# Spare matrix products of a constant tile in the light steps of an attention loop

**Profiler page.** The page is one execution under the profiler, slowest core; times in us unless marked ns, Lnnn a source line. Parts: engine busy times, 40 slices in busy tenths (PEclk is TensorE's granted clock), DMA queues, the critical chain, the costliest instruction groups (busy, mean ns, idle before and its releaser), DMA issues.

```text
span 1880.1 us, 40526 instructions
## 1 busy us (share of the span) xinstructions
PE 1644.0 (87%) x16216; PEld 1131.0 (60%) x16216; DVE 1694.6 (90%) x2665; ACT 1373.7 (73%) x1326; POOL 1450.3 (77%) x1190
## 2 busy tenths in 40 slices
PE   7997889888898888889888888888988888789998
PEld 6884666665566666655666666444455455468776
DVE  6869999999999999999999999999999999986665
ACT  2447889888888988887888888877778888732222
POOL 1442899988999988989989889899898799652232
PEclk9999999997699999977999999756589999889999
DMA  5668889997999799969897999798988998841231
GB/s 175 214 209 200 173 171 206 190 191 149 177 189 194 158 199 181 189 139 193 171 207 159 177 189 200 123 172 161 175 167 160 190 194 160 162 117 44 66 58 46
DMA packets 851527, 309.88 MB, mean 165 GB/s; under 512 B 784966, under 2 KB 813964, under 8 KB 851212
## 3 DMA queue, kind: packets, MB, share of 16 engines
q1 hardware_dynamic: 851340, 307.29, 79.4%
HBM read 74.26 MB, written 39.59 MB: 61 GB/s over the span
## 4 chain that ended last, share of the span: by engine, by line
DVE 44%; PE 22%; POOL 11%; DMA 8%; issue 7%; ACT 6%; SPq 1%; POOLq 0%; DVEq 0%; ACTq 0%
DVE S L1159 39%; POOL PT L1388 8%; DMA PP<-Pr 6%; PE PS L776 5%; ACT Pr L973 4%; PE PS L657 4%; PE PK L813 3%; PE PK L598 2%; PE PS L625 2%; PE PK L600 1%; PE PO L600 1%; PE PO L598 1%; POOL VV L1333 1%; PE PO L676 1%; DVE kam L1058 1%
## 5 line engine op out<-in xcount | busy, mean ns | idle before, releaser
L1159 DVE TENSOR_SCALAR_CACHE_REDUCE S<-PS,SQN 128x1536 f32<-128x1536 f32 (+1 forms) x768 | 1285.0, 1713 | 45.1 <-PE PS L657 37.5
L973 ACT ACTIVATE Pr<-S,MS 128x5888 uint8<-128x5888 f32 x200 | 1041.3, 5207 | 207.2 <-DVE MJ L1185 143.1
L1388 POOL CAST PT<-PP 128x1536 uint16<-128x1536 uint8 (+1 forms) x800 | 1100.7, 1420 | 112.0 <-DMA PP<-Pr 109.3
L657 PE MATMUL PS<-KT,QT 96*128 96x512 bf16 (+1 forms) x2496 | 711.7, 410 | 141.5 <-DVE S L1159 127.3
L676 PEld LDWEIGHTS PO<-VI,PT 128*128 128x128 f16 x9200 | 354.1, 99 | 226.0 <-issue 79.7
L657 PEld LDWEIGHTS PS<-KT,QT 96*128 96x128 bf16 (+1 forms) x2496 | 206.3, 104 | 354.4 <-issue 164.0
L676 PE MATMUL PO<-VI,PT 128*128 128x32 bf16 x9200 | 365.5, 180 | 11.4 <-ACT AO L923 8.0
L598 PE MATMUL PK<-WG,CT 128*128 128x128 f32 (+1 forms) x1288 | 217.9, 300 | 46.1 <-ACT VV L839 38.8
L600 PE MATMUL PK<-CT,WG 128*128 128x128 f32 (+1 forms) x1288 | 213.2, 294 | 0.0
L598 PEld LDWEIGHTS PK<-WG,CT 128*128 128x128 f32 (+1 forms) x1288 | 171.8, 197 | 52.4 <-issue 51.2
L600 PEld LDWEIGHTS PK<-CT,WG 128*128 128x128 f32 x1288 | 168.5, 194 | 1.7 <-issue 0.6
(11 more groups left out here) (149 smaller groups left out, 1501.6 us busy)
## 6 DMA issues: line engine op xcount, KB each, us to landing
CT<-ctxt SPq DMA_DIRECT2D x180, 256.0 KB, 3.2
k_rows<-KS SPq DMA_DIRECT2D x44, 512.0 KB, 4.1
q_rows<-QS SPq DMA_DIRECT2D x13, 512.0 KB, 4.2
W13F<-w13T SPq DMA_DIRECT2D x12, 352.0 KB, 3.7
PP<-Pr SPq DMA_TRANSPOSE x200, 5.9
XT<-x SPq DMA_DIRECT2D x12, 256.0 KB, 3.3
XR<-x SPq DMA_DIRECT2D x12, 256.0 KB, 3.4
base_rows<-XO SPq DMA_DIRECT2D x12, 256.0 KB, 3.4
```

Of the source, the lines that this page charges most:

```text
L657: last = pe.matmul(PS[n % 2][p0:p0 + r, f:f + w], QT[h % 3][0:PARTS * HD, q0:q0 + r], KT[h % 3][0:PARTS * HD, c * CHUNK + f:c * CHUNK + f ...
L973: act.activation(Pr[i % 2].rearrange("p t q b -> p t b q"), S[i % 2].rearrange("p (t b q) -> p t b q", b=2, q=P), ACT.Exp, bias=MS[:, i % ...
L1159: v.tensor_scalar(S[i % 2][:, c * CHUNK:c * CHUNK + CW[c]], PS[n % 2][:, 0:CW[c]], neg_step, None, ALU.mult, ALU.min, accum_out=MN[:, i % ...
L1388: gp.tensor_copy(PT[i % 2][:, 2 * t0:2 * t1, :].rearrange("p (t b) q -> p t b q", b=2), PP[i % 2][:, t0:t1, :].bitcast(U8).rearrange("p t ...
```

**Timings so far.**

| What | Value |
|---|---|
| time, median of 3 runs | 1889.3 us (1884.4 to 1890.21) |
| profiled execution: time, span | 1881.91 us, 1880.1 us |
| busy: TensorE, VectorE, ScalarE, GpSimd | 87%, 90%, 73%, 77% of the span |
| mean granted TensorE clock | 0.915 |
| chain that ended last, largest parts by engine | VectorE 44%, TensorE 22%, GpSimd 11%, DMA 8% |

**Reference program.**

```python
q = (x @ Wq + bq).reshape(1, B * N, H, hd)
kv = (cond @ Wkv + bkv).reshape(1, -1, 2, H, hd)
...
q = _fq_sym(q, axis=-1)
k = _fq_sym(k, axis=-1)
v = _fq_sym(v, axis=2)
attn = jnp.einsum('bhqd,bhkd->bhqk', q, k)
attn = jax.nn.softmax(attn.astype(jnp.float32), axis=-1)
attn = _fq_unsigned(attn, axis=-1)
out = jnp.einsum('bhqk,bhkd->bhqd', attn, v)
...
x = x + _L0_xattn_ref(_layernorm(x, axis=-1), ctx_2048, ...)
x = x + _L0_ffn_ref(_layernorm(x, axis=-1), L0_ffn_w13, L0_ffn_w2, L0_ffn_norm_w)
```

**Patch.** In each chunk of the steps without a unit (in the first of such a run only in the last two chunks), TensorE multiplies a constant tile of ones with itself four times more, 256 columns each, into the half of PK that holds nothing. In the 13 steps that turn rows it does so eight times with 128 columns in three of the four chunks. Nobody reads what is written.

```diff
+SPARE_STEPS = [i for i in range(NA) if i not in UNITS and i < ROWS_AT[0]]
+SPARE, SPARE_ROWS = 4, 8
...
+            def spare(n, cols):
+
+                w = cols.stop - cols.start
+                for _ in range(n):
+                    pe.matmul(PK[:, cols], ones[:, :], ones[:, :].unsqueeze(1).to_broadcast([P, w // P, P]),
+                              start=True, stop=True)
+
             for i in range(NA):
                 units = UNITS.get(i, [])
                 for c in range(NC_):
...
                     for unit_, k in work[c * len(units):(c + 1) * len(units)]:
                         unit(*unit_, [k])
+                    if c == NK - 2 and i in ROWS_AT:
+                        spare(SPARE_ROWS, slice(DONE_CH, C))
                     if c < NK - 1 and i in ROWS_AT:
                         rows_turn(ROWS_AT.index(i), c)
+                    if c < NK - 2 and i in ROWS_AT:
+                        spare(SPARE_ROWS, slice(DONE_CH, C))
+                    if i in SPARE_STEPS and (c > 1 or i - 1 in SPARE_STEPS):
+                        pe.wait_ge(M["s_kve"], NU + sum(step < i for step in STEP_OF_UNIT.values()))
+                        spare(SPARE, slice(2 * GC, C))
                     if i - 1 in ROWS_AT:
                         rows_product(ROWS_AT.index(i - 1), c)
```

**Outcome.** The edit hardly moved the run time (-0.36%).

The kernel with the change takes 1880.4 us, against 1887.6 us for the kernel before (medians of 17 runs each); the ratio is 0.9964 with a 95% interval of 0.9949 to 0.9979, a gain of 4 to 10 us. The two profiled executions lie closer together than the medians: their spans are 1880.1 us before and 1878.7 us after, since the profiled execution of before was one of its quicker ones. So the traces are read by stretch, not by their total.

A forecast was written before the change was run, and what follows sets the result against it. The prediction took VectorE to bound the kernel where the change acts. VectorE's excess idle time, 5.5 us in bare steps and 4.6 us in row steps, 10 us at most, was halved to 5 us: 1884 us, range 1872 to 1895.

The forecast's parts named there:

- the slow clock is nearly hidden behind its evictions: 1220 to 1260 us: three score matmuls take 1.44 us at low clock, against VectorE's 1.82 us per chunk.
- the clock to rise: Steps without a unit: expected up from 0.54, since row steps with a little more work already show 0.90 and 1.00.
- a chunk's spare products at 0.45 us: Added TensorE work per chunk: 0.45 us at high clock, 0.96 us at low; in idle time if the clock rises.
- at most 5.5 us to gain in the steps without a unit: 33 bare steps (245 us): VectorE's excess idle time over that at clock 1.00, about 5.5 us.
- 4.6 us in the row steps: Row steps up to 1489 us: VectorE's excess idle time over that at clock 1.00, 4.6 us.
- half of the sum: Both stretches: half of 10 us, 5 us, since at 1181 to 1335 us VectorE also waits 3.2 us for ScalarE's exponential.
- the 2.75 us forecast: Steps without a unit: the halved share of the 5.5 us of VectorE's excess idle time.
- the forecast was 2.3 us: Row steps up to 1489 us: the halved share of the 4.6 us of VectorE's excess idle time.
- the strongest way to the other side: 165 chunks: spare products delay the scores behind them by a tenth of 0.96 us each, 1905 us; chance of slower 0.22.

**Why the prediction was nearly right in size and wrong about the place.**

The main cause of the gain: spare products in the 13 steps that turn rows of finished heads keep TensorE at 2.4 GHz in the steps behind them, which multiply these rows by the output weights. With spare products in those 13 steps alone the kernel took 1881.6 us against 1884.7 us for the kernel before, 0.9976 of its time (0.9960 to 0.9992). With spare products in the 33 steps without a projection unit alone it took 1885.0 us, 1.0010 (0.9990 to 1.0031). The whole change took 1880.4 us against 1887.6 us, 0.9964 (0.9949 to 0.9979).

- The prediction held that VectorE bounds the kernel and that the slow clock is nearly hidden behind its evictions. That is right for the steps without a unit: where nothing else holds them, they take 7.02 us at low clock and 6.80 us at high clock, as steps 156 to 159 did, 0.9 us in all. In the row steps it was not hidden: a chunk with an output product took TensorE 2.64 us at a granted clock of 0.51, against VectorE's 1.82 us, and VectorE waited 0.72 and 0.76 us at a time. Six such steps in the trace before, of 7.2 to 8.7 us instead of 6.8 us, are the gain: 5.8 us together, of the 5.9 us by which steps 160 to 180 became shorter. VectorE's waits for scores from 1335 to 1490 us went from 5.7 us to none.
- It expected the clock to rise. Right: its mean went from 0.915 to 0.972, and in the middle of the long run without units from 0.54 to 1.00. The rows show two levels, 0.50 and 1.00. The Trainium skill (TensorE: Matmul & The Clock Gate, section Part 1: The HAM clock gate) tells of a gate with two levels, 1.2 and 2.4 GHz, that is set by the array's recent activity. The trace agrees on the levels, 0.50 and 1.00 of 2.4 GHz; TensorE's busy share in the profile did not go with them everywhere, as it was 40.00 of 40 us at 0.50 in one kernel and 33.80 of 40 us at 0.96 in another.
- It put a chunk's spare products at 0.45 us at high clock, in TensorE's idle time. Right: in the row steps the eight products start 0.45 us ahead of the scores that follow them (1417.88 and 1418.33 us), and VectorE is busy 43.8 of 44 us with them. At low clock, where 0.96 us was estimated, 0.85 us was seen.
- It counted at most 5.5 us to gain in the steps without a unit and 4.6 us in the row steps, and took half of the sum. This is the step that failed, and in both terms. It took VectorE's excess idle time in a stretch as the price of the low clock. In the steps without a unit that idle time was mostly of another origin: steps 139 to 154 took between 109.3 and 111.5 us in eight kernels, whether the clock was low or high. There VectorE's short waits for scores (2.8 us in 15 waits) turned into fewer and longer ones (5.5 us in 5) when the clock rose, with TensorE itself waiting for GpSimd's casts and for ScalarE. And the up to 1.3 us that the short runs of such steps (39 to 44 and 89 to 94) gained went back in the first step behind each: with spare products of full size in these runs, step 45 took 10.9 to 11.4 us and step 95 took 11.0 to 11.5 us; with no spare products there, 9.1 to 10.3 us and 8.8 to 9.4 us. All these steps together took 245 us before, 247 us with the whole change and 244 us with spare products in them alone: a gain of about 1 us at most, for the 2.75 us forecast.
- In the row steps the forecast was 2.3 us; 6.0 us came in the trace (276.2 us to 270.2 us for steps 160 to 199). Halving was wrong here: it was done because VectorE also waited for ScalarE's exponential in the steps without a unit, but from 1335 to 1490 us before it waited for scores alone. Even the whole 4.6 us was less than came. It stopped at 1489 us, behind which the clock was 1.00 in the one trace at hand; there that cost nothing, as all six slow steps lie ahead of 1489 us. But which turn steps let the clock fall changes from kernel to kernel: with spare products in the steps without a unit alone, two slow steps came ahead of 1489 us and five behind it, and the row steps took 278.6 us.
- It named as the strongest way to the other side that the spare products hold up the scores behind them. With the whole change no loss of this kind was seen in the row steps, where the clock was 1.00. It can be seen where the clock was low. With full-size products in the row steps alone, the clock was still 0.50 when the first turn step began: its scores came 0.85 us behind the first spare product, and the step took 8.45 us, against 7.48 us before. With products of 32 columns everywhere the clock stayed at 0.50 in the steps without a unit, a chunk took TensorE 1.93 us against 1.82 us for VectorE, and the kernel took 1889.1 us against 1884.7 us, 1.0024 (1.0008 to 1.0040).
- That the clock pays, and not the place of the spare products in the order, shows in the row steps of the eight traces. With small products in the turn steps alone, the clock still fell at some of them, and two steps behind a turn took 7.31 and 8.55 us. With no spare products in the turn steps, the steps from 161 to 194 behind a turn took 6.80 us wherever the clock was 1.00, but for one of 6.92 us in each trace.

So the total, 5 us forecast and 7 us measured, came near by luck: two errors of opposite sign.

What stays open: what sets the pace of steps 139 to 154. It is not the first of GpSimd's two rounding operations; with that left out they took 110.1 us, against 110.5 us. The exponentials wait there for the transposing DMA (15.9 us between 1181 and 1335 us before), whose issues wait for GpSimd's casts (52.7 us there), which themselves follow the exponentials; which link of this ring is the slow one was not tried. Nor is it shown why the first step behind each short run becomes longer; in step 45 the exponential waited 5.6 us for the transposing DMA after the change, against 3.8 us before.

**What to carry to other kernels.**

In this kernel a low clock cost time mainly where TensorE's work per chunk at 1.2 GHz was longer than what the bounding engine needs for a chunk. So look for the steps in which it has most to do, not for those with the lowest mean clock: here a mean of 0.90 with an output product behind each turn cost 6 us, and 0.50 with scores and value products alone cost 0.2 us a step where nothing else held the step. Then put the filler into the light step just ahead of the heavy one. Idle time of the bounding engine over a stretch is only a rough guide to what a faster partner can give. Here it was counted as 4.6 us in the row steps, where 5.9 us came, and as 5.5 us in the steps without a unit, where others also set the pace and at most about 1 us came.

**What was not expected of the hardware.**

- With four small products of 32 columns in each chunk of the steps without a unit, TensorE was busy 40.00 of 40 us by the profile (1260 to 1300 us), and the granted clock was 0.50 throughout. With four of 256 columns it was busy 33.80 of 40 us there, at 0.96. Between these two the higher busy share came with the lower clock.
- With products of 32 columns the granted clock was 1.00 from 1401 to 1489 us, in the row steps, in two kernels. In the one of them that had such products in the steps without a unit too, it was 0.50 there from 1220 to 1300 us.
